# Cross attention: reciprocals of 16 totals spread by GpSimd, instead of 512 reciprocals on VectorE

**Profile.** One profiled execution on the slowest core, in us unless ns is written; L12 is line 12 of the kernel. 1 busy time (PEld: TensorE's weight loads), 2 busy tenths in 40 slices (PEclk: granted clock), 3 DMA queues, 4 the chain that ended last, 5 costly groups with the idle time before them and its releaser, 6 DMA issues. The chain is left out here.

```text
span 3939.4 us, 53652 instructions
## 1 busy us (share of the span) xinstructions
PE 3608.6 (92%) x18464; PEld 2788.8 (71%) x18464; DVE 1864.7 (47%) x4082; ACT 1301.5 (33%) x3076; POOL 863.9 (22%) x753
## 2 busy tenths in 40 slices
PE   7888886999999978999999969999999689999998
PEld 5666665777777756777777757777777577777776
DVE  5676674555555544333233255555555443333332
ACT  3444453444444431111111134444444311111111
POOL 1111104333233325000000043332333250000000
PEclk9999997999999988999999989999999899999999
DMA  2101102000000013000000020000000131111111
GB/s 77 66 34 43 59 33 85 20 23 22 23 22 22 12 44 88 27 28 27 27 27 27 11 84 20 23 22 23 22 22 12 46 86 27 27 27 27 27 31 18
DMA packets 105973, 137.06 MB, mean 35 GB/s; under 512 B 21994, under 2 KB 50650, under 8 KB 105708
## 3 DMA queue, kind: packets, MB, share of 16 engines
q1 hardware_dynamic: 101100, 125.29, 9.7%
q0 software_dynamic: 4608, 8.39, 1.4%
HBM read 83.33 MB, written 50.33 MB: 34 GB/s over the span
## 5 line engine op out<-in xcount | busy, mean ns | idle before, releaser
L19 PE MATMUL up_mlp<-hT_hi_mlp,w_hi_mlp 128*128 128x512 f32 (+1 forms) x1408 | 563.4, 400 | 17.9 <-DVE hT_lo_mlp L1363 11.0
L20 PE MATMUL up_mlp<-hT_lo_mlp,w_hi_mlp 128*128 128x512 f32 (+1 forms) x1408 | 560.9, 398 | 0.0
L21 PE MATMUL up_mlp<-hT_hi_mlp,w_lo_mlp 128*128 128x512 f32 (+1 forms) x1408 | 560.4, 398 | 0.0
L1371 DVE SCALAR_TENSOR_TENSOR u_mlp<-up_mlp,b_col_mlp,gelu_mlp 128x512 f32<-128x512 f32 (+1 forms) x176 | 132.1, 751 | 886.7 <-ACT gelu_mlp L1314 886.7
L1314 ACT ACTIVATE gelu_mlp<-up_mlp,b_col_mlp 128x512 f32<-128x512 f32 (+1 forms) x176 | 120.9, 687 | 1023.7 <-PE up_mlp L21 1023.6
L937 ACT ACTIVATE prob_att<-score_att,minus_top_att,rnorm_att 128x384 f32<-128x384 f32 (+2 forms) x512 | 320.4, 626 | 419.3 <-DVE minus_top_att L1013 408.4
L883 PEld LDWEIGHTS o_bank_att<-v_att,probT_att 128*128 128x128 f32 x2304 | 326.3, 205 | 114.6 <-issue 105.7
L1010 DVE CUSTOM_DVE_ANT_0 score_att<-s_bank_att,mask_att 128x384 f32<-128x384 f32 (+2 forms) x512 | 231.4, 452 | 264.4 <-PE s_bank_att L863 204.2
L883 PE MATMUL o_bank_att<-v_att,probT_att 128*128 128x64 f32 x2304 | 356.0, 287 | 0.1
L19 PE MATMUL gen_att<-w_hi_att,hT_hi_att 128*128 128x512 f32 x768 | 323.1, 421 | 35.8 <-ACT raw_att L922 19.0
L778 POOL TENSOR_TENSOR rot_cos_att<-raw_att,tab_att 128x512 f32<-128x512 f32 x128 | 164.2, 1283 | 850.0 <-ACT raw_att L922 850.0
(11 more groups left out here) (152 smaller groups left out, 6268.5 us busy)
## 6 DMA issues: line engine op xcount, KB each, us to landing
z_att<-z SPq DMA_DIRECT2D x16, 1024.0 KB, 5.6
y<-z_att SPq DMA_DIRECT2D x64, 256.0 KB, 2.0
y_mlp<-y SPq DMA_DIRECT2D x16, 1024.0 KB
w_raw_mlp<-in_L_ffn_w_dram SPq DMA_DIRECT2D x60, 256.0 KB, 3.5
x_cross<-in_x_dram SPq DMA_DIRECT2D x8, 1024.0 KB, 5.8
out_dram<-x_cross SPq DMA_DIRECT2D x32, 256.0 KB, 2.1
z<-z_cross SPq DMA_DIRECT2D x32, 256.0 KB, 2.1
z<-y_mlp SPq DMA_DIRECT2D x32, 256.0 KB, 2.2
```

The lines of the kernel that those rows point to most:

```text
L19: pe.matmul(out, lhs_hi, rhs_hi, start=first, stop=False)
L20: pe.matmul(out, lhs_hi, rhs_lo, start=False, stop=False)
L21: return pe.matmul(out, lhs_lo, rhs_hi, start=False, stop=last)
L1371: dve.scalar_tensor_tensor(out=u[0:r, :], in0=bank[pair_of(p, place(c, last))][0:r, :], scalar=b1_col[0:r, 0, c:c + 1], in1=gelu[0:r, :], ...
```

**Starting point.**

| | before |
|---|---|
| median of 3 executions | 3941.79 us (3940.18 to 3948.78) |
| profiled execution, time | 3941.23 us |
| profiled execution, span | 3939.4 us |
| TensorE matmul (PE) busy in the span | 3608.6 us (92%) |
| VectorE (DVE) busy | 1864.7 us (47%) |
| ScalarE (ACT) busy | 1301.5 us (33%) |
| GpSimd (POOL) busy | 863.9 us (22%) |
| cross attention, 75 to 600 us: PE / DVE / ACT / POOL busy | 452.16 / 362.75 / 241.12 / 68.88 us |
| reciprocals on VectorE (L528) | 32, of 3.34 us each |

**Computes.**

```python
def _L0_xattn_ref(q_input, kv_input, key_padding_mask, W_Q, b_Q, W_K, b_K, W_V, b_V, W_O, b_O):
    q = q_input @ W_Q + b_Q
    k = kv_input @ W_K + b_K
    v = kv_input @ W_V + b_V
    ...
    sim = jnp.einsum('bhqd,bhkd->bhqk', q, k) / jnp.sqrt(jnp.float32(D_H))
    sim = jnp.where(mask, neg_inf, sim)
    attn = jax.nn.softmax(sim, axis=-1)
    out = jnp.einsum('bhqk,bhkd->bhqd', attn, v)
    out = out.transpose(0, 2, 1, 3).reshape(B, LQ, D_MODEL)
    return out @ W_O + b_O

x = x + _L0_xattn_ref(_layernorm(x), ctx_1024, mask, W_Q, b_Q, W_K, b_K, W_V, b_V, W_O, b_O)
x = x + _L0_ffn_ref(_layernorm(x), ...)   # two layers of local attention and MLP
```

**Modification.** VectorE takes the reciprocals of the 16 totals only. GpSimd, by a multiplication with 1.0, writes each of them over the 32 columns of its head, into the tile that TensorE transposes. GpSimd's order is set anew: the first spread stands ahead of the bias additions for the next sequence, the second and third behind them, the fourth behind the first of its four small root computations.

```diff
--- before.py
+++ after.py
@@ -156,7 +156,7 @@
         v = sb("v", [P, 2, D])
         minus_top = sb("minus_top", [P, 4, F])
         prob, probT = sb("prob", [P, 4, F, L]), sb("probT", [P, 4, F, P])
-        total, inverse = sb("total", [P, 2, HEADS]), sb("inverse", [P, 2, D])
+        total, reciprocal, inverse = sb("total", [P, 2, HEADS]), sb("reciprocal", [P, 2, HEADS]), sb("inverse", [P, 2, D])
         inverseT, oT = sb("inverseT", [P, 2, D]), sb("oT", [P, 2, D])
         oT_hi, oT_lo = sb("oT_hi", [P, K, S], F32R), sb("oT_lo", [P, K, S], F32R)
         stats2, moments2, rstd2 = sb("stats2", [P, J, 6]), sb("moments2", [P, J, 2]), sb("rstd2", [P, J])
@@ -174,7 +174,7 @@
         s_done, minus_top_done, prob_done, total_done = sem("s_done"), sem("minus_top_done"), sem("prob_done"), sem("total_done")
         bq_scaled = sem("bq_scaled")
         t_done, probT_done = sem("t_done"), sem("probT_done")
-        o_sum_done, inverse_done = sem("o_sum_done"), sem("inverse_done")
+        o_sum_done, reciprocal_done, inverse_done = sem("o_sum_done"), sem("reciprocal_done"), sem("inverse_done")
         stats2_done, moments2_done, var2_done, rstd2_done, z_done = (
             sem("stats2_done"), sem("moments2_done"), sem("var2_done"), sem("rstd2_done"), sem("z_done"))
 
@@ -279,6 +279,14 @@
                 for j in range(J):
                     pool.tensor_tensor(x[:, p, j, :], x[:, p, j, :], bo_row[:, :], ALU.add).then_inc(bo_added, 1)
 
+            def spread(n, q):
+
+                pool.wait_ge(reciprocal_done, n * J + (q + 1))
+                wait_alone(pool, consts, oT_done, n * J + (q + 1))
+                pool.tensor_scalar(inverse[:, q % 2, :].rearrange("p (h d) -> p h d", d=DH),
+                                   reciprocal[:, q % 2, :].unsqueeze(2).to_broadcast([P, HEADS, DH]), 1.0, 1.0,
+                                   ALU.mult, ALU.mult).then_inc(inverse_done, 1)
+
             root(0)
             mask_row(0, 0)
             pool.wait_ge(small_in, 4 * 16)
@@ -289,8 +297,14 @@
                 if after:
                     mask_row(n + 1, 1 - p)
                     root(n + 1)
+                spread(n, 0)
+                if after:
                     add_bias(n + 1, 1 - p)
+                spread(n, 1)
+                spread(n, 2)
                 for j in range(J):
+                    if j == 1:
+                        spread(n, 3)
                     tile = n * J + j
                     pool.wait_ge(moments2_done, tile + 1)
                     pool.tensor_tensor(rstd2[:, j:j + 1], moments2[:, j, 1:2], eps[:, 0:1], ALU.add)\
@@ -525,8 +539,7 @@
             def inverted(n, q):
 
                 dve.wait_ge(total_done, n * ITEMS + (K * (q + 1) + 4))
-                dve.reciprocal(inverse[:, q % 2, :].rearrange("p (h d) -> p h d", d=DH),
-                               total[:, q % 2, :].unsqueeze(2).to_broadcast([P, HEADS, DH])).then_inc(inverse_done, 1)
+                dve.reciprocal(reciprocal[:, q % 2, :], total[:, q % 2, :]).then_inc(reciprocal_done, 1)
 
             def scaled(n, q, after):
```

**Effect.** Change in run time: -0.61%.

The changed kernel took 3923.5 us (median of 5 executions, 3911.23 to 3924.19), the kernel before 3942.18 us in the same comparison. The medians lie 18.7 us or 0.5% apart. The ratio estimated from all executions is 0.9939, with a 95% interval of 0.992 to 0.9958, which is 0.6% faster; the means of the five executions of each kernel (3943.39 and 3919.19 us) lie 24.2 us apart. The profiled execution after took 3923.5 us; its span was 3921.7 us, 17.7 us shorter than before.

A forecast was written before the change was run, and what follows sets the result against it. TensorE was taken to set the pace where it has filler work, the handshake elsewhere. Gains of 24 us over seven sequences plus 4 us in the last, less 4 us for short waits, gave 3918 us, range 3902 to 3931.

The forecast's parts named there:

- The place of the gain: Cross attention: TensorE idles behind each sequence's first and second reciprocals; removing the fourth returns nothing, the third taken as the same.
- The size for a full sequence: Cross attention, each of seven sequences: 3.4 us gained from TensorE's waits and the clock, 24 us together.
- 1.9 us of waits: Behind a sequence's first reciprocal: TensorE sits idle for 0.41 and 1.48 us, which the change removes.
- one wait of 0.57 us: Behind a sequence's second reciprocal: TensorE sits idle for 0.57 us, which the change removes.
- The clock's part: After a sequence's first reciprocal: granted clock falls to 0.77 over 6 us; its recovery returns at most 0.9 us.
- The last sequence: End of the cross attention: no work for a next sequence fills the gaps, so 4 us more gained, an estimate.
- The short waits that stay: Cross attention: short waits that the handshake keeps, 4 us taken from the 28 us gain.
- No cost from GpSimd: Cross attention: 32 spreads, at most about 1267 ns each, 41 us on mostly idle GpSimd, no cost on the path.
- The strongest rival: Transposes in cross attention: GpSimd delivers spreads late, 32 waits of 1.3 us outweigh the gain, 3956 us; chance of slower 0.02.

The follow-up runs named there:

- the later comparison: The changed kernel once more, nothing edited, beside the kernel before on one chip: 3920.22 us (five executions) against 3943.55 us, ratio 0.9937.

**Why the prediction was right, and where it missed.**

**The main cause.** In the cross attention TensorE's scores, VectorE's negated maximum, ScalarE's exponential and TensorE's transpose hand each item on to one another. A 512-column reciprocal held VectorE for 3.34 us between two negated maxima, and TensorE then ran out of work. With the reciprocals cut to 16 columns (0.244 us) the cross attention ended 26.4 us earlier. In each of the seven full sequences (all but the last, which has no next one to prepare) the stretch from the first reciprocal to the fourth became 3.0 to 4.1 us shorter, 26.2 us in all. The first two of the four reciprocals of a sequence carry this. With these two alone shortened the kernel took 3919.17 us against 3943.55, and the cross attention ended 28.5 us earlier; with the last two alone shortened, the same amount of work taken off VectorE, it took 3940.93 us, and the cross attention ended no earlier.

**The place of the gain** was forecast rightly as far as the two halves go: I had said that TensorE waits behind the first and the second reciprocal only, and has queued work around the third and fourth. The size for a full sequence came out near, 3.4 us forecast, 24 us over seven, against 3.64, 3.61, 4.14, 2.99, 4.12, 3.64 and 4.03 us measured. But its terms did not, and that the sum came out is luck. Behind the first reciprocal I had counted 1.9 us of waits and up to 0.9 us of clock, some 20 us over seven; from the first reciprocal to the second the sequences became 1.1 to 1.8 us shorter (10.08 to 8.33 us in one), 11.5 us in all. Behind the second I had counted one wait of 0.57 us, 4 us over seven; from the second to the third each became 1.8 us shorter (11.95 to 10.15 us), 12.6 us in all. From the third to the fourth, where I had counted nothing, it was 0.1 to 0.6 us, 2.0 us in all.

**The clock's part** was added to the waits, and most of it was no gain. Before, the first sequence had a clock of 1.00 from its first reciprocal to its fourth and took 30.68 us; the second had 0.94 and took 30.67 us. The lower clock made the matmuls longer (27.05 against 25.98 us) and TensorE's idle time shorter by as much. Only in the three sequences whose clock fell behind the second reciprocal, not behind the first, was the stretch longer, 31.15 to 31.18 us: there matmuls were left over for the part behind the third reciprocal, which has no idle time (77 instead of 73 of them, 9.1 instead of 8.6 us). That is 0.5 us each, about 1.5 of the 26.2 us. The Trainium skill, page TensorE: Matmul & The Clock Gate, section "A second HAM failure mode: psum-queue depth-cycling", describes another kernel in which short idle times between groups of matmuls make the clock alternate between its two levels, at a cost in throughput. The trace agrees on the alternation (six of the seven stretches at 0.94 or 0.95 before, all at 1.00 after) but shows little of the cost in these stretches (30.67 us at 0.94, 30.68 us at 1.00).

**The last sequence** was forecast at 4 us as an estimate. From its first reciprocal to the next stage it took 50.0 us before (554.88 to 604.9) and 45.9 after (532.58 to 578.5), so 4.1. Of these, 2.7 us lie behind its fourth reciprocal (26.05 to 23.37 us), where VectorE's next instruction, the multiplication by the reciprocals, began 0.8 us after the start of the reciprocal instead of 3.2.

**The short waits that stay** were set at 4 us. The sum came out, 26.2 + 4.1 - 26.4 = 3.9 us, but not by such waits, and so by luck: 0.4 us was lost ahead of the first reciprocal, and 3.5 between the fourth reciprocal of a sequence and the first of the next, 3.1 us of it in one such stretch. That one, before, then after:

```profile
239.07:278.64 39.57, 35.52 (x191) 26.58 (x190) 23.02 (x44) 12.35 (x38) 4.85 (x11) 0.91 0.22 84
```

```profile
228.71:271.39 42.68, 38.63 (x188) 29.23 (x187) 20.31 (x45) 11.91 (x37) 5.45 (x12) 0.84 0.23 78
```

Idle time is 4.05 us in both, busy time grew by 3.1 us, and the clock fell from 0.91 to 0.84. Here the lower clock did cost time. It came back in the second profiled execution of the changed kernel (42.63 us), and in none with the spread on VectorE or with only half of the reciprocals shortened (38.93 to 39.72 us); with the last two alone a like loss of 4.0 us stood one sequence earlier. What places it stays open.

**No cost from GpSimd** was right. I had bounded a spread by the 1267 ns of a two-input addition of the same size; it took 617 ns. The reciprocal of 16 columns took 0.244 us where I had supposed 0.15, without effect. TensorE's transposes of the spread tile never waited for GpSimd, not even for the second spread, which stood behind the four bias additions. The strongest rival, a late spread with 32 waits of 1.3 us, did not occur. And GpSimd is not needed: with the spread on VectorE (428 ns each) the kernel took 3922.79 us and the cross attention ended at 578.6 us, as with GpSimd (578.5).

**What the prediction left out** is the rest of the kernel: it took the stages behind the cross attention as fixed. In the profiled execution they moved by +4.1, -0.1, -10.8 and -1.9 us, so that 17.7 us were left of 26.4. The 10.8 us were lost in the second layer's attention, unchanged code, where the same matmuls were busy 10.0 us longer at a clock of 0.91 instead of 0.93. That the change causes this is not shown: with the first two reciprocals alone shortened that stage took 732.1 us, as short as before (733.5 us), and with the last two alone 742.7 us. The forecast of 3918 us counted on 24 us; the medians differ by 18.7 us, the means of the same executions by 24.2 us, and the medians of the later comparison by 23.3 us (3920.22 against 3943.55 us).

**What to carry to other kernels.**

Do not price an instruction by its engine's total, but by what the bottleneck engine has queued while it runs: the first two of each four equal instructions were worth all of the gain in the full sequences, the last two next to nothing there, and 2.6 us where the last sequence leaves no other work. When one value is needed many times over, do the slow operation on the distinct values and spread them by a cheap one; the engine that spreads them may not matter. Do not add the cost of a lower granted clock to that of the waits before looking whether the stretch is longer for it: here 30.67 us at 0.94 and 30.68 us at 1.00. And expect unchanged stages to move by some microseconds.

**What the hardware showed that I had not expected.**

- The reciprocal on VectorE costs 3343 ns for 512 columns and 244 ns for 16, an estimate of 6.25 ns for each further column from these two sizes, while the one-input multiplication of 512 columns takes 428 ns. The Trainium skill, page VectorE: DVE Perf Modes, section "First, the fixed hardware budget", says that the reciprocal is an iterative divide with a repeat count of 8; the steep cost per column agrees in kind, and no run here shows the count.
- GpSimd's one-input multiplication of 128x512 took 617 ns, its two-input addition of that size 1267 ns. The Trainium skill, page GPSIMD Engine Reference, section "4.1 Engine selection", says that GpSimd is about half as fast as VectorE with two inputs and near line rate with one. With two inputs the ratio here is 1267 to 690 ns (VectorE's subtraction of 128x512 in the same stage), 1.8; with one it is 617 to 428 ns, 1.4.
- The clock's scatter in unchanged code: the second layer's attention took 732.1 to 744.3 us over six profiled executions of five kernels, which all have the same matmuls in it. TensorE's idle time in it moved by 3 us (62.9 to 65.8), its busy time by 10 (669.2 to 679.2).
